# GpSimd's order, the bias of part 3 and one store moved, in a chain of four conditional layers on 8 cores

## What was changed

GpSimd's first gather waits for the first half of `x` in place of the second. `act_low(0)` goes ahead of the last three `adraw` gathers; the `w3raw` gathers go one chunk later. The table `b2r` and what is made of it have 128 rows in place of 64 (the added rows are zeros), and the two `bias` matmuls stand before and after `layer3_a_late` in place of in front of the last products of their parts. SyncE issues part 3's store ahead of part 2's.

```diff
-    b2r = given("b2r", [2 * CH, P])
+    b2r = given("b2r", [P, P])
-        b2row, b2parts, ones = sb("b2row", [2 * CH, P], F32), sb("b2parts", [2 * CH, P], R32), sb("ones", [2 * CH, T // 2], R32)
+        b2row, b2parts, ones = sb("b2row", [P, P], F32), sb("b2parts", [P, P], R32), sb("ones", [P, T // 2], R32)
...
-            for n, (g, _, _) in enumerate(PARTS):
+            for n in (0, 1, 3, 2, LATE):
+                g = PARTS[n][0]
 
                 sp.wait_ge(*{0: (s_f2, 1), 1: (s_f2_dve, 1), 2: (s_f2, 2)}.get(n, (s_f2_last, n - G + 2)))
...
             pool.wait_ge(s_idx, 1)
-            pool.wait_ge(d_x[1], 16)
+            pool.wait_ge(d_x[0], 16)
             for q in range(Q):
                 gather(aguraw[:, q, :], agu_t, idx2, q, d_agu[q])
...
             b_low(1)
-            ad_gathers(5, AS)
-            pool.wait_ge(s_l2a, 1)
             for c in range(FC):
                 if 1 <= c < FC - 1:
                     b_low(c + 1)
                 act_low(c)
                 if c == 0:
+                    ad_gathers(5, AS)
+                if c == 1:
+                    pool.wait_ge(s_l2a, 1)
                     for q in range(Q):
                         gather(btraw1[:, q, :], bt1_t, idx2, q, d_bt1)
...
-                if c in (1, 2):
-                    for i in range(G * (c - 1), G * c):
+                if c in (2, 3):
+                    for i in range(G * (c - 2), G * (c - 1)):
                         gather(w3raw[:, i, :], w3t, idx3, i, d_w3)
...
-                    nc.gpsimd.tensor_scalar(ones[:], steps[0:2 * CH, 0:T // 2], 0.0, None, ALU.is_ge).then_inc(s_ones, 1)
+                    nc.gpsimd.tensor_scalar(ones[:], steps[:, 0:T // 2], 0.0, None, ALU.is_ge).then_inc(s_ones, 1)
...
             def layer3_b_late():
                 pe.wait_ge(d_small, 32)
-                bias(LATE)
...
                 if n == 0:
                     pe.wait_ge(s_w2l, 1)
-                if n == G - 1:
-                    bias(n)
...
             layer3_b(2, (0,))
+            bias(G - 1)
             layer3_a_late()
+            bias(LATE)
             layer3_b(2, (1,))
             layer3_b(G - 1)
             layer3_b_late()
...
-    b2r = np.zeros((2 * CH, P), np.float32)
+    b2r = np.zeros((P, P), np.float32)
```

## What the kernel has to compute

```python
x = x + einsum("bct,bcd->bdt", x, W0[i0])
x = x + einsum("bnr,bor->bno", einsum("bni,bri->bnr", x, B1[i1]), A1[i1])
gate = x @ Wg.T + (x @ Ag[i2].T) @ Bg[i2].T * 0.5   # 512 -> 1376
up   = x @ Wu.T + (x @ Au[i2].T) @ Bu[i2].T * 0.5
act  = silu(gate) * up
x = x + act @ Wd.T + (act @ Ad[i2].T) @ Bd[i2].T * 0.5
h = gelu(einsum("bct,bch->bht", x * (channel < len), W3[i3]) + b3[i3])
x = x + (einsum("bht,hs->bst", h, W2) + b2) * (t < seq)
```

## The kernel as it stood

| what | us |
|---|---|
| time, median of 3 runs (lowest, highest) | 161.57 (160.81, 161.81) |
| the profiled execution: time | 161.56 |
| its span, core 6, the slowest | 160.0 |
| spans of the seven other cores | 158.1 to 158.8 |
| TensorE busy (matmul) of core 6 | 152.6 (95%) |
| VectorE, ScalarE, GpSimd busy | 90.2, 73.5, 69.9 |
| mean granted clock, core 6 / the others | 0.989 / 0.996 to 1.000 |

### Its profile

One profiled execution on the slowest core, in us unless ns is written; L12 is line 12 of the kernel. 1 busy time (PEld: TensorE's weight loads), 2 busy tenths in 40 slices (PEclk: granted clock), 3 DMA queues, 4 the chain that ended last, 5 costly groups with the idle time before them and its releaser, 6 DMA issues.

```text
span 160.0 us, 2616 instructions; the slowest of 8 cores (158.1 to 160.0 us)
## 1 busy us (share of the span) xinstructions
PE 152.6 (95%) x830; PEld 131.2 (82%) x830; DVE 90.2 (56%) x134; ACT 73.5 (46%) x125; POOL 69.9 (44%) x64
## 2 busy tenths in 40 slices
PE   5869999999899999999999999999999999999992
PEld 4569999888788888888888888888887888888961
DVE  1674745746339875917149983060612184869871
ACT  3006587537316626259943421434332222696560
POOL 3627128858898888320196032333323040025311
PEclk9978999999999999999999999999999999999999
DMA  4965946999999937061121213010000000000113
GB/s 106 155 213 198 206 127 188 204 291 310 353 249 307 348 90 213 3 197 33 37 59 72 66 36 128 4 51 0 0 0 2 4 0 0 0 0 4 66 66 131
DMA packets 6796, 18.05 MB, mean 113 GB/s; under 512 B 1232, under 2 KB 1696, under 8 KB 6528
## 3 DMA queue, kind: packets, MB, share of 16 engines
q1 hardware_dynamic: 4944, 11.49, 25.4%
q0 software_dynamic: 1696, 6.37, 13.4%
q10 hardware_dynamic: 144, 0.04, 0.1%
HBM read 16.85 MB, written 1.05 MB: 112 GB/s over the span
## 4 chain that ended last, share of the span: by engine, by line
PE 87%; POOL 3%; issue 3%; DMA 2%; DVE 2%; ACT 0%; DVEq 0%; POOLq 0%; ACTq 0%
PE turn L926 48%; PE xp L926 27%; PE rank L926 9%; DMA idt<-ids 2%; POOL adraw L399 1%; PE turn L935 1%; PE xp L1016 1%; DVE w0sel L696 1%; POOL actr L416 1%; POOL btl L416 1%; DVE w0pick L350 0%; ACT bth L491 0%; DVE w0i L701 0%; DVE fo L899 0%; DVE idx L758 0%
## 5 line engine op out<-in xcount | busy, mean ns | idle before, releaser
L926 PE MATMUL turn<-xth,wgh 128*128 128x512 f32 (+1 forms) x88 | 34.6, 393 | 0.0
L926 PE MATMUL turn<-xth,wgl 128*128 128x512 f32 (+1 forms) x88 | 34.5, 392 | 0.0
L926 PE MATMUL turn<-xtl,wgh 128*128 128x512 f32 (+1 forms) x88 | 34.3, 390 | 0.0
L926 PE MATMUL xp<-wdh,actr 128*128 128x512 f32 (+3 forms) x98 | 28.1, 371 | 0.5 <-POOL actr L416 0.5
L691 DVE TENSOR_TENSOR actf<-turn,sil 128x512 f32<-128x512 f32 (+1 forms) x11 | 7.6, 690 | 33.4 <-PE turn L926 33.4
L416 POOL TENSOR_TENSOR actr<-actf,actr 128x512 fp32r<-128x512 f32 (+1 forms) x11 | 14.6, 1324 | 24.3 <-ACT actr L491 24.3
L416 POOL TENSOR_TENSOR btl<-btraw,bth 128x512 fp32r<-128x512 f32 (+1 forms) x11 | 14.4, 1305 | 22.5 <-ACT bth L491 22.4
L519 ACT ACTIVATE sil<-turn 128x512 f32<-128x512 f32 (+1 forms) x11 | 6.6, 597 | 31.1 <-PE turn L926 31.1
L673 DVE TENSOR_TENSOR wgl<-wgraw,wgh 128x1024 fp32r<-128x1024 f32 (+1 forms) x11 | 15.4, 1396 | 8.8 <-ACT wgh L491 8.7
L926 PEld LDWEIGHTS xp<-wdh,actr 128*128 128x128 f32 (+1 forms) x98 | 17.3, 189 | 3.4 <-issue 0.7
L926 PEld LDWEIGHTS turn<-xtl,wgh 128*128 128x128 f32 (+1 forms) x88 | 16.3, 185 | 3.8
(11 more groups left out here) (155 smaller groups left out, 279.4 us busy)
## 6 DMA issues: line engine op xcount, KB each, us to landing
wgraw<-wgu_t SPq DMA_DIRECT2D x10, 512.0 KB
wdraw<-wd_t SPq DMA_DIRECT2D x10, 256.0 KB
xraw<-x SPq DMA_DIRECT2D x2, 512.0 KB, 8.0
out<-fo SPq DMA_DIRECT2D x3, 256.0 KB, 2.0
wgraw<-wgu_t SPq DMA_DIRECT2D x1, 384.0 KB
w0raw<-w0t SPq DMA_DIRECT2D x1, 272.0 KB, 3.7
b1raw<-b1t SPq DMA_DIRECT2D x1, 256.0 KB, 8.6
a1raw<-a1t SPq DMA_DIRECT2D x1, 256.0 KB, 8.8
```

Of the source, the lines that this page charges most:

```text
L926: return nc.tensor.matmul(dst, stat, mov, start=start, stop=stop, skip_group_check=True)
```

## A guess before measuring

The prediction took TensorE, busy 95% of the span, to bound the kernel. Minus 0.5 us near 42 us and 0.4 us in the tail, with 0 for the rest, made minus 0.9 us: 160.7 us, range 159.7 to 161.6.

## Timing with the edit

Run time went down by 0.81%.

| | before | after |
|---|---|---|
| time, median of 15 runs each (us) | 161.57 | 160.06 |
| ratio, with its 95% interval | | 0.9919 (0.989 to 0.9947) |
| span of the slowest core in the profile | 160.0 (core 6) | 158.4 (core 7) |
| spans of the other cores | 158.1 to 158.8 | 157.0 to 158.3 |

By the ratio the change takes 1.3 us (0.9 to 1.8) off; it leaves out executions in which part of the chip ran slow, and the two medians differ by 1.5. The page and the rows of after are those of core 7 unless a core is named.

A forecast was written before the change was run, and what follows sets the result against it.

The forecast's parts named there:

- The wait near 42 us: Chunk 0's down matmuls wait 0.5 us for `actl`; made ahead of three gathers, it removes the wait: minus 0.5 us.
- What is now behind it has a chunk of some 10 us to spare: On GpSimd, the last `adraw` gathers and `w3raw`, now behind chunk 0's `actl`, have some 10 us to spare.
- The bias on 128 rows: In the tail, two bias matmuls on 128 rows give 0.4 us back on the chain to the last predicated copy.
- Part 3's store leaves earlier, but the last store still waits for that copy: At the end, the last store waits for the last predicated copy, then shares queues with part 2's; nothing added.
- The earlier first gather: GpSimd's first gather starts up to 2.85 us earlier, but no TensorE wait ends on it: 0.
- the feared collision with the second half of `x`: Earlier gathers take DMA bandwidth from `x`; layer 0's second half starts a microsecond or two later, giving 162.5 us.
- one core's clock: The slowest core's low clock between 9 and 15 us is untouched and may fall on any core in any run.

## Afterwards

### Why the prediction was right, and where its steps were not

The main cause of the gain is GpSimd's order near 42 us. TensorE reached chunk 0's down matmuls before GpSimd, busy with three gathers, had made `actl`. With that order alone changed, the stretch from the first gate matmul to the first down matmul fell from 14.6 to 13.9 us on every core, and the median span from 158.2 to 157.4 us; the ratio of the times, 0.997 (0.9938 to 1.0001), is in keeping with that but does not show it alone. The tail, from the first matmul of `layer3_a_late` to the end, gives a smaller second part, which the times alone do not show either.

- **The wait near 42 us, forecast at minus 0.5 us: right, and a little low.** The forecast took the 0.5 us of the slowest core's wait. The stretch itself lost 0.7 us. A wait in the rows is counted from the recorded end of the matmul before, 0.28 us after its start; without the wait the next matmul starts 0.12 us after that start. From start to start it was 0.76 to 0.97 us on the eight cores and became 0.12, so a row of 0.5 us hides some 0.2 us more.
- **"What is now behind it has a chunk of some 10 us to spare": wrong.** The forecast counted it as free that the gathers of `w3raw` (the last layer's weights) come a chunk later. They land while ScalarE already waits for them, 1.4 to 3.0 us on the eight cores of the profile after. That delay goes through ScalarE and GpSimd to chunk 4's down matmuls: where ScalarE waited 2.4, 2.6, 2.8 and 3.0 us, TensorE waited 0.2, 0.4, 0.6 and 0.8 us, and where ScalarE waited 2.1 us or less, TensorE did not wait. So the move by a chunk used up all that was to spare for ScalarE, and TensorE bore some 2.2 us of ScalarE's lateness and no more. In a second profile of the same kernel ScalarE waited 1.1 to 2.1 us, and no core of TensorE waited there. With the gathers of the changed kernel put back to their old place, three cores waited 0.8 to 0.9 us for another low part of GpSimd's, and the median span was 157.7 us in place of 156.9, so the old place measured worse (the two were timed on different chips, with a kernel before of 158.2 us on both).
- **The bias on 128 rows, forecast at 0.4 us on the chain to the last predicated copy: the term was mis-sized, and so was what hangs on it.** The chain to that copy lost 0.9 us (4.9 to 4.0). The forecast counted only the start of the next matmul behind a 64-row one, 0.31 in place of 0.12 us. The matmul ahead of the 64-row one and the one behind it are followed about 0.1 us late as well, so each of the two cost some 0.4 us more than a 128-row one; and the first one now lies ahead of `layer3_a_late`, between two matmuls that start 0.34 us apart with it and started 0.32 us apart without. The rows and the two new places were changed together in every run, so this division is read from the timeline and no run separates it. But with the bias alone the time did not change (ratio 1.0, 0.9975 to 1.0026), because the copy was not all that held the last store.
- **"Part 3's store leaves earlier, but the last store still waits for that copy": wrong, and with it the nothing that was added for the store.** In the kernel before, SyncE issued the stores of part 2, part 3 and the last part one after another in 1.31 us, behind part 2's residual on GpSimd, and the last store waited for that row a little longer than for the copy. Taking part 3 out of that row is what lets the shorter bias reach the end: the last store's issue came 0.37 us earlier with both edits, 0.1 us earlier with the store order alone, and 0.1 us later with the bias alone. The two errors nearly cancel, 0.4 forecast for the tail against 0.37, and that much of the sum's agreement is luck. How much of the 0.37 us reaches the time is not settled: with both edits the ratio was 0.9982 (0.9955 to 1.0009), and with the store order alone 0.9968 (0.9938 to 0.9998).
- **The earlier first gather, forecast at 0: right.** Alone it gave a ratio of 1.0014 (0.9981 to 1.0046), and the feared collision with the second half of `x` did not show in the time.

By the Trainium skill, page DMA: Bandwidth & Descriptors, section Anatomy of one DMA — SWDGE (gpsimd) path, a DMA's wait for a semaphore is done on the issuing sequencer, ahead of the dispatch. The trace agrees: part 3's copy had ended at 154.31 us on core 0 of the kernel before, and its store still stood behind part 2's, whose issue began at 154.94 us.

The forecast was 160.7 us and the time 160.06 us, within its range. Of the 1.3 us by the ratio, chunk 0's order and the tail account for about 1.1 (0.7 and 0.37), where 0.9 was forecast. The other 0.2 us lie within the interval, 0.9 to 1.8 us, and no run settles what they are.

Part of the difference may be luck with one core's clock, which the forecast had named as something that may fall on any core in any run. In the profile before, the slowest core was the one with the low granted clock from 9 to 15 us (0.72), and in the profile after no core has one. Of the fifteen times of the kernel before, eight lie from 161.42 to 162.14 us, around the profiled 161.56, and six from 160.61 to 161.09. When this kernel was timed again beside the experiments, 12 of 60 executions had a core whose mean clock was 0.987 to 0.989, and they took 161.29 to 161.85 us; the others had medians of 160.3 and 160.4 us. The changed kernel shows such a core in 3 of 17 executions, and the median of the other 14 is 160.0 us. From these groups (160.8 us for the six, 160.0 for the 14) an estimate of the gain without such a core is 0.8 us. The clocks of the fifteen executions of before are not known, so their grouping goes by the times alone; and in the second timing the same grouping gives 1.2 us, from only four executions of the changed kernel. The estimate is rough.

### What to carry to other kernels

The profile's chain of waits at the end named the last copy, but the bias alone, which made that copy 0.9 us earlier, changed nothing in the time. Where stores follow the last instruction of an engine, look at the issuing queue too: several stores that become ready together are issued one by one, three in 1.31 us here, and the last one waits for the queue and not only for its data. When an in-order engine both computes and issues gathers, put what TensorE waits for first, but then follow what was put back down to its own reader, in the engine's real times and not in chunks. A gain on a chain that another chain almost ties with needs both shortened, and one edit alone may measure as nothing, as the bias did here.

### What the runs showed of the hardware

A 64-row matmul among 128-row ones cost some 0.4 us more here than a 128-row matmul of the same width. The timeline of weight loads of the kernel before, core 6, shows its load starting with its own matmul (both at 154.34 us), and the next load with the next matmul (both at 154.65 us):

```profile
154.34 0.18 PEld L926 LDWEIGHTS xp<-ones,b2parts 64*128 64x128 f32 x1 [0.36 <-issue]
...
154.65 0.19 PEld L926 LDWEIGHTS xp<-gh,w2h 128*128 128x128 f32 x1
154.76 0.19 PEld L926 LDWEIGHTS xp<-gh,w2l 128*128 128x128 f32 x1
```

The third load there starts 0.12 us ahead of its matmul (154.88 us), as among 128-row matmuls elsewhere in this tail. By the Trainium skill, page TensorEngine Tiling (Array Packing), section Key Properties, switching the tiling mode drains TensorE. The trace is in keeping with it, with 0.31 us from the 64-row matmul's start to the next one's, where 128-row matmuls of the same width follow every 0.12 us; the mode itself is not in the trace. Matmuls on 96 rows among 128-row ones, in the same tail, cost nothing extra; they too are followed after 0.12 us (the first row merges two):

```profile
151.23 0.40 PE L926 MATMUL xp<-wdh,actr 96*128 96x256 f32 x2
151.47 0.28 PE L926 MATMUL xp<-wdl,actr 96*128 96x256 f32 x1
151.59 0.28 PE L926 MATMUL xp<-bdh,t1h 128*128 128x256 f32 x1
```

Each store of the tail held SyncE for 0.33 to 0.41 us of issue, whether of 128 or 256 KB, and three took 1.31 us.

TensorE's clock near the start differs from core to core. In the profile with the store order alone, core 3 ran layer 0's 32 matmuls at a mean granted clock of 0.72 over 9 to 15 us, between the two levels of 1.2 and 2.4 GHz, after standing 2.28 us idle; core 1 ran them at a granted clock of 1.00 after 0.98 us idle. The timeline has core 3's matmuls first and then core 1's:

```profile
9.39 5.39 PE L927 MATMUL xp<-w0i,xraw 128*128 128x128 f32 x32 [2.28 <-DMA xraw<-x]
...
9.11 3.81 PE L927 MATMUL xp<-w0i,xraw 128*128 128x128 f32 x32 [0.98 <-DMA xraw<-x]
```

The same 32 matmuls take 5.39 in place of 3.81 us, and that core's span is 159.8 us where the others have 157.6 to 158.4: a low clock in this one stretch goes with a loss as large as the gain of this whole change. The wait alone does not decide it. In the changed kernel with `w3raw` put back, core 5 stood 2.18 us idle before the same matmuls and then ran them at a granted clock of 1.00; what sets the clock off is not shown here.
